# An attention and experts layer in fp32 on one core: the first head's query turned by ScalarE and GpSimd, and one weight remainder made by GpSimd

### What does this kernel compute?

```python
# x: (8, 512, 256), 16 heads, ranks 64, NOPE 128, ROPE 64
q = (x @ wq_a_w + wq_a_b) @ wq_b_w + wq_b_b
q_nope, q_pe = (q[..., :NOPE], q[..., NOPE:])
ckv = x @ wkv_a_w + wkv_a_b
compressed_kv, k_pe = (ckv[..., :KV_LORA], ckv[..., KV_LORA:])
kv = (compressed_kv @ wkv_b_w + wkv_b_b).reshape(bs, seq_len, N_HEADS, NOPE + V_HD)
q_pe = _apply_rope(q_pe, cos, sin)        # k_pe too, one for all heads
scores = jnp.einsum('bqhd,bkhd->bhqk', qf, kf) / math.sqrt(V_HD)
probs = jax.nn.softmax(scores, axis=-1)
out = jnp.einsum('bhqk,bkhd->bqhd', probs, v)
x = _layernorm(x + out @ wo_w + wo_b)
x = _layernorm(x + experts(x))            # 6 of 8 gated, 2 shared hidden blocks
```

### What does the change do?

Three things. (1) `roped[:, 0]` was one VectorE operation (add bias, multiply with `rope[:, 0]`). Now ScalarE copies it out of PSUM with the bias, ahead of its exponentials of block 1, and GpSimd multiplies the 64 rotated rows with the cosines (the other rows were multiplied with ones) ahead of its addition of `rot`. The semaphore that frees `q_bank` for chunk 1 and starts GpSimd, `q_evac[0]`, is now set by ScalarE. (2) The same in the lead-in for the first pair. (3) The low half of pairs 4 to 7's query weights (128x1536) is subtracted by GpSimd at the end of its step 0 instead of by VectorE in block 3 of step 0.

```diff
-        rot_set, q_evac, q_cos = sem("rot_set"), sems("q_evac", 2), sem("q_cos")
+        rot_set, q_evac, q_cos = sem("rot_set"), sems("q_evac", 2), sems("q_cos", 2)
@@ scalar
+            def query_first(Q):
+                act.wait_ge(qproj[0], Q.n1)
+                act.wait_ge(q_lo_set[0], Q.n1)
+                act.activation(roped[:, 0], q_bank[:], ACT.Identity, bias=b_q[:, Q.pair, 0:1]).then_inc(q_evac[0], 1)
@@ scalar, step
                 for k in range(BLOCKS):
+                    if k == 1 and Q is not None:
+                        query_first(Q)
                     if k == 2 and Q is not None:
                         query_evac(Q)
                         query_high(Q, 0)
@@ scalar, lead-in
             act.wait_ge(b_q_set, 1)
+            query_first(first)
             query_high(first, 0)
@@ vector
-            def query_first(Q):
-                dve.wait_ge(qproj[0], Q.n1)
-                dve.wait_ge(q_lo_set[0], Q.n1)
-                dve.scalar_tensor_tensor(out=roped[:, 0], in0=q_bank[:], scalar=b_q[:, Q.pair, 0:1], in1=rope[:, 0],
-                                         op0=ALU.add, op1=ALU.mult).then_inc(q_evac[0], 1)
@@ vector, step
-                        if k == 1 and Q is not None:
-                            query_first(Q)
                         turn_block(S, k - 1, O is None and S.pair < 2)
@@ vector, step, k == 3
-                        if O is None and S.pair == 0:
-                            weights_low(3, 4, PAIRS)
@@ vector, lead-in
-            query_first(first)
@@ gpsimd
             def query_roped(Q, N=None):
                 pool.wait_ge(q_evac[0], Q.n1)
+                pool.wait_ge(q_lo_set[1], Q.n1)
+                pool.tensor_tensor(roped[0:ROPE, 0], roped[0:ROPE, 0], rope[0:ROPE, 0], ALU.mult).then_inc(q_cos[0], 1)
+                pool.wait_ge(q_cos[0], Q.n1)
                 pool.tensor_tensor(roped[0:ROPE, 0], roped[0:ROPE, 0], rot[0:ROPE], ALU.add).then_inc(q_added[0], 1)
                 query_low(Q, 0)
@@ gpsimd, end of step
+                if O is None and S.pair == 0:
+                    pool.wait_ge(wq_hi_set, 3)
+                    pool.tensor_tensor(wq_split[:, 4:, 1, :], wq_raw[:, 4:].rearrange("p a c m -> p a (c m)"),
+                                       wq_split[:, 4:, 0, :].bitcast(F32), ALU.subtract).then_inc(wq_lo_set, 1)
```

More of the change, by code:

```diff
@@ L1358, in query_roped @@
                 pool.wait_ge(q_lo_set[0], Q.n2)
-                pool.tensor_tensor(roped[RANK:P, 1], roped[RANK:P, 1], rope[RANK:P, 1], ALU.mult).then_inc(q_cos, 1)
-                pool.wait_ge(q_cos, Q.n1)
+                pool.tensor_tensor(roped[RANK:P, 1], roped[RANK:P, 1], rope[RANK:P, 1], ALU.mult).then_inc(q_cos[1], 1)
+                pool.wait_ge(q_cos[1], Q.n1)
                 pool.tensor_tensor(roped[RANK:P, 1], roped[RANK:P, 1], rot[RANK:P], ALU.add).then_inc(q_added[1], 1)
```

### What does the profiler show before the change?

One profiled execution on the slowest core, in us unless ns is written; L12 is line 12 of the kernel. 1 busy time (PEld: TensorE's weight loads), 2 busy tenths in 40 slices (PEclk: granted clock), 3 DMA queues, 4 the chain that ended last, 5 costly groups with the idle time before them and its releaser, 6 DMA issues.

```text
span 1240.8 us, 18870 instructions
## 1 busy us (share of the span) xinstructions
PE 1166.1 (94%) x5680; PEld 794.5 (64%) x5680; DVE 1009.9 (81%) x1369; ACT 700.6 (56%) x1607; POOL 670.0 (54%) x503
## 2 busy tenths in 40 slices
PE   7889999999999999999999999999959899999995
PEld 5555566556556555655655565565537788888885
DVE  2799889899988989998898898989826666777764
ACT  2565566666656666675666666566624455444451
POOL 2355566656656656665665656565704444444444
PEclk7999999999999999999999999999979999999998
DMA  9277788788888878888877888878860111111011
GB/s 334 62 179 179 174 201 196 178 199 206 197 196 203 191 175 203 199 205 196 201 191 177 202 196 207 194 179 197 222 174 18 52 51 34 50 51 51 17 34 35
DMA packets 109118, 192.35 MB, mean 155 GB/s; under 512 B 30104, under 2 KB 67744, under 8 KB 108576
## 3 DMA queue, kind: packets, MB, share of 16 engines
q1 hardware_dynamic: 63456, 168.45, 54.0%
q10 hardware_dynamic: 45632, 23.55, 8.0%
HBM read 44.06 MB, written 9.44 MB: 43 GB/s over the span
## 4 chain that ended last, share of the span: by engine, by line
PE 53%; DVE 17%; SPq 10%; issue 6%; DMA 5%; ACT 4%; POOL 4%; ACTq 1%; POOLq 0%; DVEq 0%
PE u_bank L492 11%; SPq L339 9%; DVE arena L1059 6%; PE s_bank L530 5%; PE q_bank L462 4%; DVE neg_max L1112 4%; PE s_bank L532 4%; PE s_bank L531 4%; PE s_bank L642 4%; PE s_bank L643 4%; PE s_bank L644 4%; DMA arena<-arena 3%; PE z_bank L659 1%; PE z_bank L661 1%; PE z_bank L660 1%
## 5 line engine op out<-in xcount | busy, mean ns | idle before, releaser
L855 ACT ACTIVATE arena<-s_bank,neg_max 128x512 f32<-128x512 f32 x512 | 347.3, 684 | 205.0 <-DVE neg_max L1112 200.7
L1112 DVE TENSOR_REDUCE neg_max<-s_bank 128x2 f32<-128x1024 f32 x256 | 306.8, 1198 | 43.4 <-PE s_bank L532 42.1
L1059 DVE STREAM_TRANSPOSE arena<-arena 128x1024 f32<-128x1024 f32 x256 | 315.4, 1232 | 7.7 <-DMA arena<-arena 5.8
L1346 POOL TENSOR_TENSOR q_lo<-roped,q_hi 128x512 fp32r<-128x512 f32 x128 | 167.8, 1311 | 199.0 <-ACT q_hi L790 199.0
L492 PE MATMUL u_bank<-arena,v_lat 128*64 128x512 f32 x1024 | 250.2, 610 | 11.8 <-DMA arena<-arena 11.8
L530 PE MATMUL s_bank<-k_split,q_hi 128*128 128x512 f32 x512 | 215.4, 421 | 14.5 <-DMA k_split<-k_split 6.8
L532 PE MATMUL s_bank<-k_split,q_lo 128*128 128x512 f32 x512 | 201.7, 394 | 0.0
L531 PE MATMUL s_bank<-k_split,q_hi 128*128 128x512 f32 x512 | 201.1, 393 | 0.0
L1405 POOL TENSOR_TENSOR u_lo<-arena,u_hi 128x512 fp32r<-128x512 f32 x64 | 87.5, 1370 | 169.0 <-ACT u_hi L939 169.0
L530 PEld LDWEIGHTS s_bank<-k_split,q_hi 128*128 128x128 f32 x512 | 96.4, 188 | 86.4 <-POOL q_lo L1346 41.0
L492 PEld LDWEIGHTS u_bank<-arena,v_lat 128*64 128x64 f32 x1024 | 62.9, 137 | 133.7 <-issue 115.4
(11 more groups left out here) (152 smaller groups left out, 2116.5 us busy)
## 6 DMA issues: line engine op xcount, KB each, us to landing
arena<-arena SPq DMA_DIRECT2D x1024, 128.0 KB, 3.7
inv_b<-inv_scratch ACTq DMA_DIRECT2D x126, 128.0 KB, 4.1
x_t<-in_xT SPq DMA_DIRECT2D x8, 512.0 KB, 4.1
x_b<-in_x SPq DMA_DIRECT2D x8, 512.0 KB, 4.0
k_split<-k_split ACTq DMA_DIRECT2D x16, 256.0 KB, 4.8
x_scratch<-z SPq DMA_DIRECT2D x8, 512.0 KB, 3.7
x_t<-x_scratch SPq DMA_DIRECT2D x8, 512.0 KB, 4.1
x_b<-x_scratch SPq DMA_DIRECT2D x8, 512.0 KB, 3.3
```

The source lines that it names most:

```text
L855: e = act.activation(probs[:, k % 2, m * SEQ:(m + 1) * SEQ], s_bank[k % 2][:, m], ACT.Exp, bias=neg_max[:, S.buf, j:j + 1], accum_out=sums ...
L1059: dve.transpose(rows[:, k // 2, 8 * (k % 2):8 * (k % 2) + 8], probs[:, k % 2].rearrange("p (a g c) -> p a g c", a=8, g=4)).then_inc(turned ...
L1112: dve.tensor_reduce(neg_max[:, S.buf, 2 * k:2 * k + 2], s_bank[k % 2][:], AX.X, ALU.max, negate=True).then_inc(rowmax[k], 1)
L1346: pool.tensor_tensor(q_lo[:, Q.buf, h], roped[:, h], q_hi[:, Q.buf, h].bitcast(F32), ALU.subtract)\
```

### How long did it take before?

| what | value |
|---|---|
| time, median of 3 runs | 1239.01 us (1238.05 to 1239.96) |
| profiled execution | 1242.7 us, span 1240.8 us |
| busy in the span | PE 94%, DVE 81%, ACT 56%, POOL 54% |
| chain that ended last | PE 53%, DVE 17%, SPq 10%, issue 6%, DMA 5%, ACT 4%, POOL 4% |
| steady attention, 155 to 400 us | PE 238.86, DVE 223.65, ACT 155.01, POOL 148.88 us busy of 245 |
| same stretch, granted TensorE clock | 1.00 |
| opening, 32 to 62 us | PE 24.90, DVE 21.25, ACT 15.99, POOL 11.22 us busy of 30 |

### What was expected?

The prediction took TensorE as nearly full in the steady attention, VectorE close behind, so most relief could not return as time. Terms 10 + 2.5 - 1.3 - 4, about 7 us, gave 1232 us, range 1222 to 1242 us.

### Did it help?

New time over old: 0.9954, so close to no change.

| kernel | median | range | runs |
|---|---|---|---|
| before | 1239.1 us | 1238.05 to 1243.9 | 9 |
| after | 1234.39 us | 1231.82 to 1237.54 | 9 |

The ratio is 0.9954 with a 95% interval of 0.9938 to 0.997: 5.7 us gained, with an interval of 3.7 to 7.7 us (the plain medians differ by 4.7). The two profiled executions lie 10.6 us apart in span (1240.8 and 1230.2). The one of before ran 3.6 us over its kernel's median and the one of after 2.3 us under its own, so the spans must not be read as the gain.

A forecast was written before the change was run, and what follows sets the result against it.

The forecast's parts named there:

- The opening: Step 1's first row maximum, behind the 2.78 us subtraction: of ScalarE's 4.15 us idle, about 2.5 us come back.
- The steady gain of 10 us: Steady attention: 1.3 us a batch, about 10 us, a fifth of what leaves VectorE, from weight-load and regrouped-block waits.
- local readings: Steady steps: multiplication fits GpSimd's 1.3 us idle, addition ends about as before, evacuation wait (27.3 us) can return, low-halves wait stays.
- The batch boundary term: Batch boundaries: four normalisations ahead of ScalarE's new copy bring the query 0.7 us later, 7 times, about 4 us lost.
- The lead-in: Lead-in for the first pair: 1.3 us lost to the multiplication that is now serial.
- The other side: Every step: GpSimd's longer chain ends later, scores wait 0.2 us more, gain used up, about 1245 us; slower had chance 0.17.

### Why the time was right and the reasons were not

**The range held, by terms that missed on both sides.** I forecast 1232 us from about 1239: 10 us from the steady steps, 2.5 from the opening, less 1.3 in the lead-in and 4 at the turns of the batches (7 times 0.7 us, which is 4.9). The sum was right by luck. The time came out at 1234.4 us, ratio 0.9954 (0.9938 to 0.997). The gain stands in the opening. With the weight subtraction alone moved to GpSimd and the query path (the copy on ScalarE, the multiplication on GpSimd) left as before, the kernel took 1233.9 us, ratio 0.9957 (0.9942 to 0.9972). With the query path alone changed it took 1239.2 us, ratio 0.9994 (0.998 to 1.0008). The cause of the outcome is one operation run once: VectorE's 2.78 us subtraction ahead of a row maximum, for which TensorE stood idle and after which it ran at half its clock. The step that holds it (from the second pair to the third) shrank by 4.35 us between the two kernels, and by 5.5 us (20.37 to 14.85) between the two with a TensorE product left out. What else of the 5.7 us there is lies within the interval of 3.7 to 7.7 us and is put down to nothing.

**The opening was the right mechanism at half its size.** I counted 2.5 us for the subtraction that stood before step 1's first row maximum. The step it stood in shrank from 19.21 to 14.86 us, by 4.35. TensorE's wait for `rot`, which comes behind that maximum, fell from 3.63 to 0.91 us: 2.7 us, the forecast part. The other 1.6 us, as the rows have it, are TensorE's clock; no run changed the clock by itself. It had been idle for those 3.63 us, its granted clock read 0.50 from 52 to 54 us, and the matmuls behind the wait took 1.07 and 3.21 us where they take 0.74 and 1.95 us at a granted clock of 1.00: 0.33 and 1.26 us. Missing from my sum was what a bottleneck engine pays after it has waited. The Trainium skill, page "TensorE: Matmul & The Clock Gate", section "What's actually happening", has the array at 1.2 GHz when it was idle and at 2.4 GHz when it was busy. This trace agrees: 0.50 behind the 3.63 us wait, and 1.00 where the wait was 0.91 us.

**The steady gain of 10 us was not there.** I took a fifth of VectorE's relief as time, because TensorE was nearly full and VectorE close behind. A batch took 107.96 us before and 108.04 us after. Most local readings were right: the multiplication fitted into GpSimd's idle 1.3 us a step (69.6 us of waiting before its addition became 4.2), the addition ended 0.3 to 0.4 us ahead of the second head's evacuation before and 0.4 to 0.5 us ahead of it after in the steps of 12.45 us, the wait for the first head's evacuation went from 27.3 to 5.7 us, and the wait for the low halves stayed near 38 us. But the wait for the evacuation was a wait of the weight loads, which run ahead of the matmuls. Of the 21.6 us that it lost, 21.1 came back as idle time of the same weight loads with no releaser (17.0 us before, 38.1 after), and three of a batch's eight steps took 12.45 us in both kernels. Other steps did move, and the gains and losses cancelled. The step towards each batch's sixth pair (13.58 us, now 13.00) gained 0.6 us. The step to the eighth lost 0.4 (12.45, now 12.88) and the step to the next batch's second pair 0.1 to 0.6 (14.4 to 14.6, now 14.7 to 15.1). In the step towards the sixth pair, read in one batch, ScalarE waited 2.63 us for a row maximum before and 1.62 after; where its gain came from was not tried by itself. Leaving out the new multiplication too kept the batch at 108.06 us, so GpSimd's longer work did not eat a gain either. No run left out ScalarE's new copy, so that the copy took back what VectorE's relief gave stays possible. And with one TensorE product a step left out, the batch took 106.93 us with the old query path and 107.01 us with the new, so a full TensorE alone did not hide one.

**What the turn of a batch shows.** DMA waits over the same 540 us, 240 to 780, of the kernel before and then of the changed one:

```profile
PEld s_bank L530 <- DMA k_split<-k_split: 6.7, 5, 1.4
PEld u_bank L492 <- DMA arena<-arena: 6.1, 9, 1.0
PE s_bank L530 <- DMA k_split<-k_split: 4.6, 5, 1.0
PE u_bank L492 <- DMA arena<-arena: 2.6, 5, 0.6
```
```profile
PEld u_bank L492 <- DMA arena<-arena: 11.7, 11, 2.2
PE u_bank L492 <- DMA arena<-arena: 7.4, 5, 1.7
PEld s_bank L530 <- DMA k_split<-k_split: 3.5, 5, 1.2
PE s_bank L530 <- DMA k_split<-k_split: 1.4, 4, 0.7
```

TensorE's own waits for the copied keys fell from 4.6 to 1.4 us, and those for the regrouped blocks rose from 2.6 to 7.4. I read this so: keys that come sooner only brought TensorE sooner to the values, whose blocks came no sooner. That the regrouping is the chain that holds the batch at 108 us is read from these waits; it was not changed by an experiment, and what sets the batch in full stays open.

**The batch boundary term was right in kind and not in size.** I expected the query 0.7 us later in each batch, for the four normalisations that stand ahead of the new copy. They do so, and the exponentials behind them come late; in the changed kernel:

```profile
425.04 0.67 ACT L786 ACTIVATE roped<-q_bank,b_q 128x512 f32<-128x512 f32 x1
425.61 0.67 ACT L862 ACTIVATE arena<-s_bank,neg_max 128x512 f32<-128x512 f32 x1
...
427.09 0.50 PE L530 MATMUL s_bank<-k_split,q_hi 128*128 128x512 f32 x1 [0.15 <-ACT arena L862]
```

GpSimd's addition ended 0.8 us ahead of the second head's evacuation before and 1.4 us behind it here, so the query came later than I forecast. The step lost only some 0.4 us, about 3 us over 7 batches, which the gain at the sixth pair paid back. With the subtraction alone moved, the step to the eighth pair stayed at 12.46 us, so this loss is the query path's. It stayed without the multiplication (12.9 us), so it is not GpSimd's.

**The lead-in** was forecast to lose 1.3 us to the serial multiplication. The first scores waited 1.22 us for GpSimd's low half in the changed kernel and 0.27 us with the subtraction alone moved, and started at 23.76 against 22.84 us: 0.9 us, in the two traces in which the granted clock was 1.00 from 15 to 32 us. The traces of the other kernels had 0.60 (the kernel before) to 0.90 there. The kernel with the subtraction alone moved has the same lead-in as the kernel before and was granted 1.00 where that was granted 0.60, so this difference is between executions. The step from the first pair to the second, which took 14.75 us in the one and 13.12 in the other, may owe its difference to that.

**The other side, 1245 us by a longer chain on GpSimd, did not come,** as the weight loads' waits for the low halves did not grow: 38.3 us before and 36.1 after, from 155 to 900 us.

### What carries over to other kernels?

Before relief of a second busy engine is priced as a share, measure the length of each step from an instruction that runs once a step: a wait of weight loads or an engine at 90% busy is no sign that the step would shorten (here 27.3 us of such waits and a VectorE that was 91% busy stood for no time). An operation that runs once, in an opening where the bottleneck engine stands idle behind it, can be worth more than one that runs 64 times; add to its duration what TensorE's clock loses after the wait, here 1.6 us. Split a change of several parts and time each, as a right total can hide wrong terms.

### What did the runs show of the hardware?

A VectorE operation that reads two operands from SBUF, the on-chip memory, took longer when it met an operation of GpSimd. The moved subtraction took 2.78 us for 1536 columns, while the same operation on 1152 columns took 1.36 us, which scales to 1.81. It began at 46.01 us, while GpSimd was busy with this:

```profile
45.90 1.29 POOL L1346 TENSOR_TENSOR q_lo<-roped,q_hi 128x512 fp32r<-128x512 f32 x1 [2.80 <-ACT q_hi L790]
```

GpSimd ended at 47.19 us, 1.18 us into it, and about 1.0 us of the 2.78 is more than the columns ask for. The key's low half shows the same (min/median/max ns), before and then after:

```profile
L1033 DVE SCALAR_TENSOR_TENSOR k_split<-k_rope,k_split x8: 683/1430/1465, 20.6 to 790.5; 128x512 fp32r<-128x512 f32 x8
```
```profile
L1041 DVE SCALAR_TENSOR_TENSOR k_split<-k_rope,k_split x8: 647/651/692, 16.8 to 781.7; 128x512 fp32r<-128x512 f32 x8
```

Its median fell from 1430 to 651 ns although nobody touched it; the change only shifted when GpSimd works. Before, it started 0.39 us into a GpSimd subtraction of 1.27 us (358.64 and 358.25 us). In the changed kernel it starts first, and GpSimd's subtraction takes 1.60 us:

```profile
349.74 0.65 DVE L1041 SCALAR_TENSOR_TENSOR k_split<-k_rope,k_split 128x512 fp32r<-128x512 f32 x1
```
```profile
349.93 1.60 POOL L1343 TENSOR_TENSOR q_lo<-roped,q_hi 128x512 fp32r<-128x512 f32 x1 [1.18 <-ACT q_hi L795]
```

The Trainium skill, page "SBUF — State Buffer", section "SBUF: two separate sides", calls the port pair that VectorE and GpSimd share an exclusive lock: whoever starts first has it for a whole instruction, and a VectorE operation with two SBUF inputs needs it. The rows agree: 1430 against 651 ns on VectorE, and 1.60 against 1.27 us on GpSimd. So the price of 2.78 us on VectorE most likely held a wait of about 1.0 us for GpSimd, which the move took away as well; on GpSimd itself the same 1536 columns took 3.46 us.
